# A gated cross-attention model in two layers on eight cores: token ids placed by narrow one-hot matmuls, block count among the slot operations, layer two entered keys first, scatter operands in four tensors

**Profile.** The page is one execution under the profiler, slowest core; times in us unless marked ns, Lnnn a source line. Parts: engine busy times, 40 slices in busy tenths (PEclk is TensorE's granted clock), DMA queues, the critical chain, the costliest instruction groups (busy, mean ns, idle before and its releaser), DMA issues.

```text
span 726.8 us, 20634 instructions; the slowest of 8 cores (709.5 to 726.8 us)
## 1 busy us (share of the span) xinstructions
PE 631.1 (87%) x6360; PEld 556.6 (77%) x6360; DVE 549.1 (76%) x2058; ACT 435.7 (60%) x1127; POOL 416.5 (57%) x666
## 2 busy tenths in 40 slices
PE   5999999999986149999999389999999999891657
PEld 3888888888875049999998378888888888671557
DVE  3789898889875446666665278899888888569994
ACT  3888888888863024444444168878887888331521
POOL 5344677766774745555452466778888773320814
PEclk9999999999996569999999789999999999996565
DMA  4222132220000013232236122222111110000000
GB/s 91 57 58 74 45 95 67 54 57 24 22 17 5 8 47 72 71 74 68 71 70 55 37 49 65 78 70 78 48 31 29 34 34 4 3 0 1 0 1 15
DMA packets 38429, 32.31 MB, mean 44 GB/s; under 512 B 9024, under 2 KB 32323, under 8 KB 38323
## 3 DMA queue, kind: packets, MB, share of 16 engines
q1 hardware_dynamic: 30960, 21.33, 11.1%
q0 software_dynamic: 6368, 8.89, 6.6%
q10 hardware_dynamic: 995, 0.77, 0.4%
HBM read 23.79 MB, written 7.18 MB: 43 GB/s over the span
## 4 chain that ended last, share of the span: by engine, by line
PE 75%; DVE 14%; issue 4%; DMA 2%; ACT 1%; POOL 1%; DVEq 1%; another core or an unknown queue 0%; ACTq 0%; POOLq 0%
PE S L976 18%; PE S L1171 9%; PE B L1182 8%; PE B L1015 8%; PE PT L993 7%; PE B L1031 3%; PE B L956 2%; PE B L1009 2%; PE B L966 2%; PE PT L990 2%; PE B L957 2%; DVE E L1427 2%; DMA Xg<-x_rows,order 2%; DVE i L1878 2%; PE B L947 2%
## 5 line engine op out<-in xcount | busy, mean ns | idle before, releaser
L976 PE MATMUL S<-Kbd,G 128*128 128x308 f32 x512 | 163.3, 443 | 3.2 <-ACT G L745 2.8
L745 ACT ACTIVATE G<-B,bq 32x128 f32<-32x128 f32 x256 | 92.0, 360 | 60.1 <-PE B L966 50.1
L617 POOL DMA_INDIRECT Xg<-x_rows,order x71 | 72.5, 1022 | 66.4 <-PE PT L1160 54.2
L1416 DVE TENSOR_REDUCE mx<-S 128x8 f32<-128x616 f32 x128 | 100.1, 782 | 11.7 <-PE S L976 9.9
L1427 DVE TENSOR_TENSOR E<-S,mx 128x512 f32<-128x512 f32 (+1 forms) x256 | 108.5, 466 | 0.2
L976 PEld LDWEIGHTS S<-Kbd,G 128*128 128x128 f32 x512 | 89.0, 193 | 24.5 <-issue 4.0
L775 ACT ACTIVATE PTs<-PT 128x512 f32<-128x512 f32 (+1 forms) x192 | 94.3, 522 | 6.7 <-PE PT L993 3.3
L753 ACT ACTIVATE E<-E 128x616 f32<-128x616 f32 x128 | 91.8, 717 | 6.7 <-DVE E L1427 3.3
L1015 PE MATMUL B<-Vbd,PTs 128*64 128x18 f32 x2048 | 81.3, 211 | 3.4 <-issue 2.1
L1015 PEld LDWEIGHTS B<-Vbd,PTs 128*64 128x64 f32 x2048 | 72.4, 139 | 12.3 <-issue 5.1
L587 POOL DMA_INDIRECT YG<-y_rows,slot_i x64 | 63.0, 985 | 31.8 <-DMA y_rows<-ysb 17.2
(11 more groups left out here) (243 smaller groups left out, 1284.5 us busy)
## 6 DMA issues: line engine op xcount, KB each, us to landing
y_rows<-ysb SPq DMA_DIRECT2D x71, 64.0 KB
w<-in_w SPq DMA_DIRECT2D x16, 256.0 KB
ctxT<-in_ctxT SPq DMA_DIRECT2D x64, 58.0 KB
X<-in_x SPq DMA_DIRECT2D x8, 256.0 KB, 3.1
x_rows<-shared SPq DMA_DIRECT2D x32, 64.0 KB, 1.8
Xg<-x_rows,order POOLq DMA_INDIRECT x71
id_rows<-ids,row_u POOLq DMA_INDIRECT x64
YG<-y_rows,slot_i POOLq DMA_INDIRECT x64
```

The costliest lines, as they stand in the source:

```text
L617: nc.gpsimd.indirect_dma_start(out=Xg[b % NX][:], out_offset=None, in_=x_rows, in_offset=bass.IndirectOffsetOnAxis(ap=order[:, b:b + 1], a ...
L745: cp = nc.scalar.activation(QZ[tile.par][rows, q, :], B6[rows, 0:P], ACT.Identity, bias=bq[l][rows, 0:1])
L976: mm = nc.tensor.matmul(SB[b][:, q % 2, 0:QH * LK], QZ[tile.par][:, q, :], Kbd[tile.par][:].rearrange("p h k -> p (h k)"), start=True, sto ...
L1416: nc.vector.tensor_reduce(m.rearrange("p (q h) -> p q h", q=2), sc, AX.X, ALU.max).then_inc(s["smax_ready"], 1)
```

**Timings so far.**

| what | value |
|---|---|
| time, median of 3 runs | 731.08 us (730.72 to 734.91) |
| the profiled execution's own time | 728.65 us |
| span of the profile (slowest core, core 3) | 726.8 us |
| spans of the cores | 709.5 to 726.8 us |
| PE busy, of the span | 631.1 us, 87% |
| VectorE (DVE) busy | 549.1 us, 76% |
| ScalarE (ACT) busy | 435.7 us, 60% |
| GpSimd (POOL) busy | 416.5 us, 57% |
| chain that ended last | PE 75%, DVE 14%, issue 4%, DMA 2% |

**Computes.**

```python
x = x + tanh(g_xattn[0]) * xattn0(layernorm(x), ctx)   # 16 heads of 8, 77 keys of width 64
x = x + tanh(g_ffn[0])   * moe(layernorm(x))           # 8 experts, top 2, 128 -> 512 -> 128
x = x + tanh(g_xattn[1]) * xattn1(layernorm(x), ctx)
x = x + tanh(g_ffn[1])   * peer(layernorm(x))          # product keys, 8 heads x top 8 of 1024 experts
# moe
logits = flat_x @ W_router + b_router
top_vals, top_idx = jax.lax.top_k(logits, 2)
for e in range(8):
    h = jax.nn.relu(flat_x @ W1[e] + b1[e])
    y = h @ W2[e] + b2[e]
    final_output += y * (router_weights[:, e] * expert_mask)[:, None]
```

**Modification.**

- **Table of ids on chip.** For every tile and choice GpSimd makes two one-hots (`hot`): of the place in the block (128 wide), and of the block relative to the expert, 8 experts x 5 = 40 wide, times the token id less 2048. A matmul of the two (`table`), one to eight per group of tiles accumulated, gives for each group a 128 x 40 table. Ranks are carried on within a block (`within`, `offs`). After the last group the tables are turned, and five matmuls with a 0/1 matrix (`take`) made from the expert's first block add them up into `order`. VectorE makes the one-hots of the last two tiles. The 64 indirect writes, the DRAM table, its load, the value loads and the eight copies are gone.
- **Block count between slot operations.** The operations that count the blocks stand between those that make the last group's slots. The slots of the second-last groups are made ahead of the last tile's normalisation. The expert of each block (`eb`) is found after `order`. The slots for `fetch` are computed in steps 8 to 13 of the expert blocks.
- **Layer two's entry.** The first tile's key projection and value projection, with `Kbd`, are made ahead of its layer norm, 10 filler matmuls (`busy`) follow, and VectorE's order of work for the first three tiles is another. Filler matmuls also stand in the passage to the experts (`busy_low`, 2 and 4) and at the program's start (4 more).
- **Scatter in four tensors.** `U` and `RS` are four tensors of 32 columns each, in place of two of 64 and one of 128.

Blank lines are left out.

```diff
-CONSTS = {"iota": P, "upto": EXPERTS * EXPERTS, "first": EXPERTS, "ids": TILES, "before": P, "half": 2}
+REACH = CT + 1
+REL = EXPERTS * REACH
+CONSTS = {"iota": P, "upto": EXPERTS * EXPERTS, "first": EXPERTS, "ids": TILES, "before": P, "half": 2,
+          "mine": 3 * EXPERTS, "blocks": BCOLS}
+ID_SHIFT = TOKENS // 2
+NHOT = 2 * CT
+SLOW = 8
+VIRTUAL = 15
 NAR = 4
...
+def tables_at(step):
+    return [c for c, (t, n) in enumerate(ROUTE_GROUPS) if t + n - 1 in sends_at(step - 2)]
+def virtual(c):
+    return c if c < SLOW else {SLOW: 9, SLOW + 1: 12, SLOW + 2: 14}[c]
+IN_STEPS = max(c for step in range(TILES - 1) for c in tables_at(step)) + 1
+Y_AT = 8
+LOGITS, TAKE, ORDER, EXPERT, YSLOTS = 1, 2, 3, 4, 5
...
+        slot_u = mb("slot_u", [P, 2, TILES], U32)
+        place_u, place = mb("place_u", [P, 2, 2, TILES], U32), mb("place", [P, 2, 2, TILES])
...
+        id_turned = mb("id_turned", [P, 5, P], F16)
+        take = mb("take", [P, 5, BCOLS], F16)
+        reach, mine = mb("reach", [P, VIRTUAL, EXPERTS]), mb("mine", [P, 5, 3 * EXPERTS])
+        begin, base_y = mb("begin", [P, 5]), mb("base_y", [P, VIRTUAL, EXPERTS])
         dl, el, den = (mb(n, [P, TILES]) for n in ("dl", "el", "den"))
         pr = mb("pr", [P, 2, TILES])
...
         nbf, ends, base = (mb(n, [P, EXPERTS]) for n in ("nbf", "ends", "base"))
-        cnt = mb("cnt", [P, EXPERTS])
         ends2 = mb("ends2", [P, EXPERTS, EXPERTS])
-        starts = mb("starts", [1, EXPERTS], U32)
         passed = mb("passed", [1, BCOLS, EXPERTS])
...
-        RS = sb("RS", [P, 2, 2, EHI, P], F16)
+        RS = [sb(f"RS{i}", [P, 2, 2, EHI, 32], F16) for i in range(4)]
...
+        U = [sb(f"U{i}", [P, P, P // 4], F16) for i in range(4)]
         AR = [sb(f"AR{i}", [P, 2, EHI, 32]) for i in range(NAR)]
...
+        def hot(eng, t):
+            for c in range(2):
+                eng.tensor_scalar(pos_hot[:, t % NHOT, c, :], iota_h[:], place[:, 0, c, t:t + 1], None, ALU.is_equal)
+                last = eng.tensor_scalar(row_hot[:, t % NHOT, c, :], iota_h[:, 0:REL], place[:, 1, c, t:t + 1], parts["ids"][:, t:t + 1],
+                                         ALU.is_equal, ALU.mult)
+            return last
...
             def kbd(tile, l):
                 g = tile + l * TILES
-                pool.wait_ge(s["xk_evac"], g.t + 1)
+                if g.t == TILES:
+                    pool.wait_ge(s["keys_ahead"], 1)
+                else:
+                    pool.wait_ge(s["xk_evac"], g.t + 1)
                 later(pool, s["s_done"], (g.t - 1) * NS)
...
             def send(t):
                 if t == 0:
-                    pool.wait_ge(s["zero_sent"], 16)
                     pool.wait_ge(s["ones_set"], 2)
                 pool.wait_ge(s["slots_ready"], group_of(t) + 1)
-                for c in range(2):
-                    nc.gpsimd.indirect_dma_start(out=id_rows, out_offset=bass.IndirectOffsetOnAxis(ap=row_u[:, c, t:t + 1], axis=0),
-                                                 in_=ids[:, t:t + 1], in_offset=None).then_inc(s["id_sent"], 16)
+                if t >= NHOT:
+                    pool.wait_ge(s["tab_done"], group_of(t - NHOT) + 1)
+                hot(nc.gpsimd, t).then_inc(s["hot_ready"], 1)
             def gather():
-                pool.wait_ge(s["order_ready"], 1)
+                pool.wait_ge(s["routed"], ORDER)
...
                 if l == 1:
                     fetch(0)
                     fetch(1)
+                    kbd(Tile(0, 0), l)
                 ln_rstd(Tile(0, 0), l)
...
-                for t in range(2):
-                    ln_rstd(Tile((t + 1) // 2, (t + 1) % 2), l)
-                    kbd(Tile(0, t), l)
-                    if l == 1:
-                        fetch(t + 3)
+                if l == 0:
+                    for t in range(2):
+                        ln_rstd(Tile((t + 1) // 2, (t + 1) % 2), l)
+                        kbd(Tile(0, t), l)
+                else:
+                    ln_rstd(Tile(0, 1), l)
+                    fetch(3)
+                    kbd(Tile(0, 1), l)
+                    ln_rstd(Tile(1, 0), l)
+                    fetch(4)
...
                 if l == 0:
-                    route_rstd(TILES - 1)
-                    for at in range(TILES, TILES + SEND_LAG + 1):
-                        for t in sends_at(at):
-                            send(t)
+                    for t in sends_at(TILES):
+                        send(t)
+                        if t == sends_at(TILES)[0]:
+                            route_rstd(TILES - 1)
+                    for t in sends_at(TILES + 2):
+                        send(t)
                     gather()
...
+                def keys_evac(tile):
+                    g = tile + TILES
+                    act.wait_ge(s["v_proj"], g.t + 1)
+                    act.wait_ge(s["kbd_ready"], g.t - 1)
+                    nc.scalar.activation(KT[tile.par], B6[:, P:P + LK], ACT.Copy).then_inc(s["keys_ahead"], 1)
...
+                if l == 1:
+                    keys_evac(Tile(0, 0))
+                    v_evac(Tile(0, 0))
                 xk_evac(Tile(0, 0))
...
+                    def table_move(c, to, source):
+                        act.wait_ge(s["tab_done"], c)
+                        return nc.scalar.activation(to, source, ACT.Copy)
+                    table_move(SLOW - 1, id_table[:, SLOW - 3:SLOW - 1, :], TAB_PS.rearrange("p (g r) -> p g r", g=2))\
+                        .then_inc(s["tab_moved"], 1)
                     for t in range(TILES - 2, TILES):
                         xrt_evac(t)
-                    act.wait_ge(s["dl_ready"], 1)
-                    nc.scalar.activation(el[:], dl[:], ACT.Exp).then_inc(s["el_ready"], 1)
-                    act.wait_ge(s["eb_ready"], 1)
+                    table_move(SLOW, id_table[:, SLOW - 1, :], TAB_LAST).then_inc(s["tab_moved"], 1)
+                    table_move(SLOW + 1, id_turned[0:3 * REL, 0:2, :], S0[0:3 * REL, 0, 0:2 * P].rearrange("p (j n) -> p j n", j=2))
+                    table_move(SLOW + 1, id_turned[0:2 * REL, 2, :], S0[0:2 * REL, 0, 2 * P:3 * P]).then_inc(s["tab_moved"], 1)
+                    table_move(SLOW + 2, id_turned[0:REL, 3, :], PTB[SLOW % 2][0:REL, 0:P]).then_inc(s["tab_moved"], 1)
+                    act.wait_ge(s["routed"], LOGITS)
+                    nc.scalar.activation(el[:], dl[:], ACT.Exp).then_inc(s["tab_moved"], 1)
+                    table_move(SLOW + 3, id_turned[0:REL, 4, :], PTB[(SLOW + 1) % 2][0:REL, 0:P]).then_inc(s["tab_moved"], 1)
+                    act.wait_ge(s["routed"], EXPERT)
                     x_evac(0)
...
+                for _ in range(n):
+                    nc.tensor.matmul(S1[:, 1, :], ones[:], ones[:, None, :].to_broadcast([P, 4, P]), start=True, stop=True)
             pe.wait_ge(s["wva_set"], 2)
             busy(3)
...
+                def keys_first(tile):
+                    g = tile + TILES
+                    pe.wait_ge(s["y_evac"], BLOCKS)
+                    pe.wait_ge(s[f"ctx_loaded{tile.par}"], (g.half + 1) * 16)
+                    nc.tensor.matmul(B6[:, P:P + LK], wk[1][:], ctxT[tile.par][:, KM:KM + LK], start=True, stop=True)
...
                     g = tile + l * TILES
-                    pe.wait_ge(s["q_evac"], QPARTS * (g.t + 1))
+                    if g.t != TILES:
+                        pe.wait_ge(s["q_evac"], QPARTS * (g.t + 1))
...
+                if l == 1:
+                    keys_first(Tile(0, 0))
+                    value_rows(Tile(0, 0))
+                    busy(10)
                 pre(Tile(0, 0))
                 if l == 0:
                     busy(1)
                 query(Tile(0, 0))
+                for q in range(QH):
+                    scores(Tile(0, 0), q)
                 if l == 0:
-                    for q in range(QH):
-                        scores(Tile(0, 0), q)
...
-                        scores(Tile(0, 0), q)
+                if l == 0:
+                    busy(2)
                 query(Tile(0, 1))
                 if l == 0:
+                    busy(2)
                     pe.wait_ge(s["ones_set"], 1)
...
                         ranks(c)
+                def table(c):
+                    t0, n = ROUTE_GROUPS[c]
+                    if c == NGROUPS - 1:
+                        pe.wait_ge(s["hot_late"], 1)
+                    else:
+                        pe.wait_ge(s["hot_ready"], t0 + n)
+                    each = [(t % NHOT, ch) for t in range(t0, t0 + n) for ch in range(2)]
+                    for i, (t, ch) in enumerate(each):
+                        ends = dict(start=(i == 0), stop=(i == len(each) - 1))
+                        if c >= SLOW:
+                            mm = nc.tensor.matmul(PTB[c % 2][0:REL, 0:P], row_hot[:, t, ch, :], pos_hot[:, t, ch, :], **ends)
+                        else:
+                            to = TAB_LAST if c == SLOW - 1 else TAB_PS[:, REL:] if c == SLOW - 2 else TAB_PS[:, 0:REL]
```

(202 more changed lines are left out.)

99 lines of the change are left out of this document (64 added, 35 removed).

**Outcome.** New time over old: 0.9631, so faster.

| | before | after |
|---|---|---|
| time, median of 4 runs each | 731.0 us (730.72 to 734.91) | 705.43 us (703.78 to 734.46) |
| ratio, 95% interval | | 0.9631 (0.9582 to 0.9679) |
| span of the profile, slowest core | 726.8 us, core 3 | 701.9 us, core 6 |

One of the four runs after (734.46 us) was slow, with the cores of one die at a lower granted clock; it is in the median but not in the ratio. The kernel is 3.7% faster, about 26 us by the medians.

The account below looks back on a forecast made before the run. The prediction took nearly all of the span as pipelined PE work, with the change acting mainly on two passages where PE waits. Its terms, -10 -1.5 -3.5 +3 +1 = -11, gave 720 us, range 711 to 728.

Parts of the forecast that it names:

- Layer one's attention: Stage where PE is 202.60 of 210 us busy: 40 added table matmuls cost about 2.4 us, 3 us given in all.
- GpSimd has slack: In layer one's attention: GpSimd's one-hots replace its indirect writes and have slack; part of the 3 us cost term.
- First passage: Layer one's attention to the experts: about 10 us leave the path; fillers give back 1 to 2 us of clock.
- Second passage: Experts into layer two: keys and value projection go ahead, ten fillers hold the clock up; 3 to 4 us gained.
- The four scatter tensors: Scatter in the last stage: splitting its operands into four tensors changes nothing.
- Start and slots within the experts: Program start and expert blocks: fillers and slot computations there cost up to 1 us.
- The strongest way to the other side: GpSimd's slow operations delay 25 steps by 0.5 us, fillers cost 4 us; near 737 us, slower by over 1% 0.05.

**Why the prediction was wrong: the attention stage lost its disturbance, and that was booked as a cost.**

The time went from 731.0 to 705.4 us, a ratio of 0.963. A gain was forecast, with its likeliest time 720 us and a range of 711 to 728 us; the gain was over twice the forecast one.

**The main cause.** The largest single piece, 11 us, came from layer one's attention. Before, the four cores of one die took 206.0 us there and those of the other 195.0 us; after, all take 195.4 us, and the kernel's time is that of its slowest core. What disturbed the one die were GpSimd's 64 indirect DMAs of token ids, which the change replaces by one-hots on chip. With them left out of the kernel before, and the blocks gathering whole tiles, the stage took 193 to 194 us on both dies and the kernel 712.6 us instead of 732.0. With indirect reads of 4-byte words put in their place, and all else as in that run, it took 206.4 us again on one die, and the kernel 730.1 us. With as many plain DMAs of 128 4-byte packets from SyncE's queue the stage took 193 us. And put back into the kernel after, in place of the one-hots, the writes brought 213.0 us on one die and 201.6 us on the other, where every fourth step is about 1 us longer, as PE waits for VectorE. So GpSimd's indirect DMAs do it, be they reads or writes; neither small packets nor writes to DRAM do. Whether it takes their indirection or only their issue by GpSimd is open, as plain DMAs from GpSimd were not tried. What shows of it is idle time of VectorE: on a disturbed core 6.7 to 7.5 us before ten of the residual additions (they add a tile's attention output to the tokens), which start 1.0 to 1.2 us behind the matmul that they wait for, and none on the cores of the quiet die. PE in turn waits for VectorE, on core 3 for 1.2 us in five places. Near the stage's end come gaps of about 0.6 us between single matmuls, put down to nothing; on three of the four disturbed cores of the kernel before the clock fell from 1.00 to 0.50 there. The last three steps alone make 7.0 us of the 11.8 us between core 3 and core 4. By which link GpSimd's DMAs bring about this idle time is open.

The Trainium skill, in DMA: Bandwidth & Descriptors, section SWDGE vs HWDGE vs iDMA, says that for DMAs issued from GpSimd a program on its cores computes the descriptors and appends them to a ring in SBUF, while hardware makes those of SyncE and ScalarE. The runs agree so far as the two kinds differ here (206.4 against 193 us on the worse die); that the ring is the link is shown by none.

**Layer one's attention, forecast as a cost of 3 us.** This is the step that failed. It counted only new work, 40 table matmuls above all. Their price of 0.06 us each was taken from a row that was called a rank matmul; the row is of the router's logits (L1065, `B<-wr`). The table matmuls were cheaper, eight of them take 0.36 us: without indirect DMAs and without tables the stage takes 193.6 us in the mean of the cores, with tables 195.4 us, so all the new work costs 1.8 us where 3 were forecast. What was missed is larger: the removed DMAs cost PE time. On the slowest core the stage became 11.5 us shorter where it was to be 3 us longer, and these 14.5 us are about the whole miss of the sum (720 against 705.4 us). It had been said that GpSimd has slack, which is true, and taken from there that its work was free. The figures of the kernel before held the hint: the medians of the dies were 724.4 and 712.8 us, so eight cores with the same program differed by 11.6 us, and no step of the sum asked why. The forecast read PE as 202.60 of 210 us busy on the slowest core, and took that for a full engine, where a core of the other die reached the same point 11 us earlier.

**First passage, forecast as 10 us off the path and 1.5 us of clock back.** The mechanism was right, the size a little high: 28.8 us became 20.7 us, and the experts behind it 142.2 us became 141.9 us, so 8.4 us in place of 11.5. From the last slot to the first gather it is 6.8 us where 6 were expected, and 15.0 before. Six filler matmuls are a part of the shortfall: 3.53 us of filler lie in front of the five matmuls that add up the block order. With all six left out, the passage took 18.4 us and the experts 143.1 us. In the mean of the cores they cost 2.3 us and give back 1.2 us: the first block's matmuls take 1.71 us without them for what takes 0.89 us at the full clock. On cores 4 to 7 nothing came back (143.4 us with, 143.2 us without); on two of them the clock fell again at 251 us in spite of the fillers. That sum rests on the stretches of one profile of each; the two times, 701.0 us without and 705.4 us with the fillers, were not taken beside each other. Some 2.7 us of this passage's gain come from the mere absence of the indirect DMAs, as the kernel before without them took 26.1 us here.

**Second passage, forecast at 3.5 us.** Nearly right: 27.9 us became 25.0 us, a gain of 2.9 us. The granted clock over the layer's first steps is 1.00 where it was 0.50, and the value projection left the path. How much of this is the fillers and how much the order of work was not tried apart.

**The four scatter tensors, forecast to change nothing.** Wrong: the last stage went from 98.8 to 96.8 us, and with the old tensors put back it took 99.1 us. The one-hots are weights, read column by column with a step of 64 elements before and 32 after, and a weight load went from a median of 239 to 170 ns; put back, it was 238 ns. The clock has no part in it, as the medians at a granted clock of 0.50 and of 1.00 are 238 and 241 ns before, and 169 and 175 ns after. The widths of `U` and `RS` were changed together, so the step of the moving operand may have its part. The Trainium skill, in SBUF — State Buffer, section Door 1: The DMA port swizzle, says that a step is free only while accesses stay in the same line of 16 bytes. The steps here, 128 and 64 bytes, are both past that, so by that rule neither is free; the loads show that past it the size of the step still counts.

**Start and slots within the experts, forecast at up to 1 us.** Nothing of it is seen: layer one's first turn starts at 26.3 us on the slowest core after and at 26.0 us before, and the experts took 0.3 us less in the mean.

**The strongest way to the other side**, GpSimd's one-hots holding up the steps, did not come: its operations for one choice take 607 and 499 ns, 2.2 us a tile, about as long as the two DMAs that they replace (1006 ns each in the mean, and a gap of 0.27 us), so its load stayed as it was (416.5 us busy before, 415.7 us after).

Together, on the slowest core of each profile (726.8 to 701.9 us): -11.5 in layer one's attention, -8.5 in the first passage, +0.7 in the experts, -2.8 in the second passage, -0.7 in layer two's attention, -2.4 in the last stage and +0.3 at the start make -24.9 us.

**What to carry to other kernels.**

When cores that run the same program differ by more than a per cent, cut their traces at the same events before forecasting: the stage in which they part can have a cost that busy shares don't show, as it had here, and the slowest core sets the time. Suspect an indirect DMA of GpSimd beside a dense matmul pipeline, even when GpSimd has slack, the data is tiny and nobody waits for it: here 64 of them cost 17.5 us of the kernel (730.1 against 712.6 us). On-chip work took their place at 1.8 us in that stage; plain DMAs on SyncE's queue left the stage alone, but the passage behind it became 6.8 us longer as the table's load waited for them. Put filler matmuls so that none stands in program order in front of the operation that the path waits for.

**What the runs showed of the hardware.**

- GpSimd's indirect DMAs of 128 4-byte words, two a step, made layer one's attention 11 us longer on the four cores of one die. Which die it was differed: die 0 in the first profile, die 1 in the later runs, there by 9 to 16 us over the whole span in each of 13 runs of the kernel before.
- On the disturbed cores VectorE stood idle 6.7 to 7.5 us before ten residual additions whose matmul had ended 1.0 to 1.2 us before; without the DMAs, or with plain ones from SyncE, it stood idle 0.6 to 1.5 us before one.
- As many DMAs of 128 4-byte packets from SyncE's queue left that stage at 193 us on all eight cores; the profile counts 144 packets for each of them, and 32 for each of GpSimd's.
- A fp16 weight load of 128 columns took 239 ns at a step of 128 bytes between columns and 170 ns at 64 bytes, with a mean granted clock of 0.60 and 0.57 over the two stretches; with the old tensors put back it was 238 ns at 0.56. Within a kernel it was the same at a granted clock of 0.50 and of 1.00 (238 and 241 ns; 169 and 175 ns).
- A stretch of 3 us with PE busy for 1.20 us was followed by a fall of the granted clock from 1.00 to 0.50, in the midst of a pipeline that is else 96% busy.
